# Another set of queue orders, and the second output store on another DMA queue, in a cross-attention and soft-MoE kernel

### What does this kernel compute?

```python
# x [16,112,256], context [16,375,256]; 8 heads of 64; 16 experts of 64 slots, hidden width 512
q, k, v = heads(ln(x) @ Wq), heads(context @ Wk), heads(context @ Wv)
x = x + merge(softmax(q @ k.T * 64**-0.5) @ v) @ Wo + bo
y = ln(ln(x)) * norm_g + norm_b                       # routing input
se = (ln(slot_embeds) * slot_g + slot_b) * scale
logits = einsum('bnd,esd->bnes', y, se)
dispatch = softmax(logits, over tokens)
combine = softmax(logits, over all slots)
slots = einsum('bnd,bnes->besd', y, dispatch)
gate = gelu(slots @ Wg[e] + bg[e])
up = slots @ Wu[e] + bu[e]
eout = (gate * up) @ Wd[e] + bd[e]
out = x + einsum('bns,bso->bno', combine, eout)
```

### What was edited?

It has three parts. The order of the turns, their banks, the engine that moves each one and the order of the operations in all four compute queues are replaced; no arithmetic is added or removed. Beside the copies out of PSUM, two operations change engine: the low halves of the first key weight and of the second context go from GpSimd to VectorE. In ScalarE's queue the third down weight's high part goes from ahead of the copy of slots (1, 1) to behind the third gate, and batch 1's copy of the transposed routing input goes ahead of the second slot maximum in VectorE's. In TensorE's queue the first half of batch 1's output product stands behind its last attended values. The store of `out[1]` is issued from ScalarE's queue in place of SyncE's. The core of the diff:

```diff
@@ -182,29 +182,29 @@
...
     TURNS = (
-        ("k", 0, 0, 4), ("k", 0, 1, 5), ("k", 0, 2, 6), ("k", 0, 3, 7), ("q", 0, 0, 5), ("q", 0, 1, 6),
-        ("k", 1, 1, 5), ("v", 0, 0, 5), ("k", 1, 3, 6), ("k", 1, 2, 7), ("v", 1, 1, 4), ("k", 1, 0, 7),
-        ("v", 0, 2, 5), ("p", 0, 0, 7), ("p", 0, 1, 5), ("v", 0, 1, 4), ("v", 1, 2, 7), ("p", 0, 4, 4),
-        ("p", 0, 3, 7), ("p", 0, 5, 5), ("p", 0, 2, 6), ("v", 1, 0, 4), ("a", 0, 0, 6), ("p", 1, 0, 5),
-        ("p", 1, 1, 4), ("a", 0, 1, 7), ("p", 1, 2, 4), ("p", 1, 5, 5), ("p", 1, 4, 7), ("a", 1, 0, 5),
-        ("p", 1, 3, 7), ("o", 0, 0, 6), ("a", 1, 1, 7), ("e", 0, 1, 6), ("e", 0, 0, 4), ("o", 1, 0, 5),
-        ("x", 0, 0, 6), ("e", 0, 3, 7), ("e", 0, 2, 4), ("x", 1, 0, 4), ("d", 0, 0, 4), ("m", 0, 0, 5),
-        ("d", 0, 1, 7), ("s", 0, 0, 4), ("b", 0, 0, 5), ("s", 0, 1, 6), ("s", 0, 2, 7), ("d", 1, 0, 4),
-        ("s", 0, 3, 5), ("m", 1, 0, 7), ("s", 1, 0, 4), ("s", 1, 1, 5), ("b", 1, 0, 7), ("d", 1, 1, 6),
-        ("s", 1, 2, 6), ("s", 1, 3, 5),
+        ("k", 0, 0, 4), ("k", 0, 1, 5), ("k", 0, 2, 6), ("k", 0, 3, 7), ("q", 0, 0, 5), ("k", 1, 1, 4),
+        ("q", 0, 1, 6), ("k", 1, 2, 4), ("v", 0, 0, 5), ("v", 1, 1, 6), ("k", 1, 3, 7), ("k", 1, 0, 6),
+        ("v", 0, 1, 7), ("p", 0, 1, 4), ("p", 0, 0, 7), ("v", 0, 2, 6), ("v", 1, 2, 5), ("p", 0, 2, 6),
+        ("p", 0, 4, 4), ("p", 0, 5, 5), ("v", 1, 0, 7), ("p", 0, 3, 6), ("a", 0, 0, 4), ("p", 1, 2, 7),
+        ("e", 0, 1, 6), ("p", 1, 1, 4), ("p", 1, 0, 5), ("a", 0, 1, 7), ("a", 1, 0, 7), ("p", 1, 4, 6),
+        ("p", 1, 3, 5), ("p", 1, 5, 7), ("o", 0, 0, 4), ("e", 0, 3, 5), ("a", 1, 1, 7), ("e", 0, 0, 7),
+        ("o", 1, 0, 5), ("x", 0, 0, 4), ("e", 0, 2, 6), ("x", 1, 0, 5), ("d", 0, 0, 5), ("m", 0, 0, 6),
+        ("d", 0, 1, 5), ("s", 0, 0, 4), ("s", 0, 1, 6), ("b", 0, 0, 5), ("s", 0, 2, 7), ("d", 1, 0, 5),
+        ("s", 0, 3, 6), ("m", 1, 0, 7), ("s", 1, 0, 5), ("s", 1, 1, 4), ("b", 1, 0, 7), ("d", 1, 1, 6),
+        ("s", 1, 2, 6), ("s", 1, 3, 4),
     )
...
     ACT_MOVES = (
-        ("k", 0, 3), ("k", 1, 1), ("k", 1, 2), ("v", 1, 1), ("k", 1, 0), ("v", 0, 2), ("p", 0, 0), ("v", 0, 1),
-        ("p", 0, 3), ("p", 1, 0), ("a", 0, 1), ("p", 1, 2), ("p", 1, 5), ("a", 1, 0), ("a", 1, 1), ("e", 0, 1),
-        ("x", 0, 0), ("e", 0, 3), ("e", 0, 2), ("b", 0, 0), ("s", 0, 2), ("d", 1, 0), ("s", 0, 3), ("s", 1, 1),
-        ("d", 1, 1),
+        ("k", 0, 0), ("q", 0, 0), ("k", 1, 1), ("k", 0, 2), ("k", 0, 3), ("k", 1, 3), ("k", 1, 0), ("k", 1, 2),
+        ("v", 0, 1), ("v", 0, 2), ("p", 0, 4), ("v", 1, 0), ("p", 0, 3), ("p", 0, 5), ("p", 1, 0), ("a", 0, 1),
+        ("a", 1, 0), ("p", 1, 4), ("p", 1, 3), ("e", 0, 3), ("e", 0, 0), ("x", 0, 0), ("e", 0, 2), ("d", 0, 1),
+        ("s", 0, 2), ("d", 1, 0), ("s", 0, 0), ("s", 0, 3), ("s", 1, 1),
     )
     DVE_MOVES = (
-        ("k", 0, 0), ("k", 0, 1), ("k", 0, 2), ("q", 0, 0), ("q", 0, 1), ("k", 1, 3), ("v", 0, 0), ("p", 0, 1),
-        ("v", 1, 2), ("p", 0, 4), ("p", 0, 2), ("p", 0, 5), ("v", 1, 0), ("a", 0, 0), ("p", 1, 1), ("p", 1, 4),
-        ("p", 1, 3), ("o", 0, 0), ("e", 0, 0), ("o", 1, 0), ("x", 1, 0), ("d", 0, 0), ("m", 0, 0), ("d", 0, 1),
-        ("s", 0, 0), ("s", 0, 1), ("m", 1, 0), ("s", 1, 0), ("b", 1, 0), ("s", 1, 2), ("s", 1, 3),
+        ("k", 0, 1), ("q", 0, 1), ("v", 1, 1), ("p", 0, 0), ("v", 0, 0), ("p", 0, 1), ("v", 1, 2), ("p", 0, 2),
+        ("a", 0, 0), ("p", 1, 2), ("p", 1, 1), ("e", 0, 1), ("p", 1, 5), ("o", 0, 0), ("a", 1, 1), ("o", 1, 0),
+        ("x", 1, 0), ("d", 0, 0), ("m", 0, 0), ("b", 0, 0), ("s", 0, 1), ("m", 1, 0), ("s", 1, 0), ("b", 1, 0),
+        ("d", 1, 1), ("s", 1, 3), ("s", 1, 2),
     )
...
@@ -301,9 +301,8 @@
...
             load_expert(e)
-        for b in range(B):
-            sp.wait_ge(s_sum, b + 1)
-            sp.dma_start(out[b], acc[:, b, :]).then_inc(s_out, 16)
+        sp.wait_ge(s_sum, 1)
+        sp.dma_start(out[0], acc[:, 0, :]).then_inc(s_out, 16)
         sp.wait_ge(s_out, 16 * B)
...
@@ -577,49 +576,49 @@
...
         project_q(0)
-        project_q(1)
         project_k(1)
...
         scores(0, 1)
+        project_q(1)
+        project_k(2)
         project_v(0, 0)
-        project_k(3)
-        project_k(2)
         scores(0, 2)
...
         scores(0, 3)
+        project_k(3)
         project_k(0)
+        project_v(0, 1)
+        scores(1, 0)
+        transpose_probs(0, 1)
+        transpose_probs(0, 0)
         project_v(0, 2)
-        scores(1, 0)
-        transpose_probs(0, 0)
-        transpose_probs(0, 1)
-        project_v(0, 1)
         scores(1, 1)
         project_v(1, 2)
+        transpose_probs(0, 2)
         scores(1, 2)
         transpose_probs(0, 4)
+        transpose_probs(0, 5)
+        project_v(1, 0)
+        scores(1, 3)
         transpose_probs(0, 3)
-        transpose_probs(0, 5)
-        transpose_probs(0, 2)
-        scores(1, 3)
-        project_v(1, 0)
         attend_values(0, 0)
+        transpose_probs(1, 2)
+        transpose_embeddings(1)
+        transpose_probs(1, 1)
         transpose_probs(1, 0)
-        transpose_probs(1, 1)
         attend_values(0, 1)
-        transpose_probs(1, 2)
-        transpose_probs(1, 5)
-        transpose_probs(1, 4)
         project_out(0, 0)
         attend_values(1, 0)
+        transpose_probs(1, 4)
         transpose_probs(1, 3)
+        transpose_probs(1, 5)
         project_out(0, 1)
+        transpose_embeddings(3)
+        attend_values(1, 1)
         project_out(1, 0)
-        attend_values(1, 1)
-        transpose_embeddings(1)
         transpose_embeddings(0)
...
         transpose_x2(0)
-        transpose_embeddings(3)
         transpose_embeddings(2)
...
@@ -630,8 +629,8 @@
...
         gather_slots(0, 0)
+        gather_slots(0, 1)
         spread_rowmax(0)
-        gather_slots(0, 1)
         gather_slots(0, 2)
...
@@ -653,8 +652,8 @@
...
         down(2)
+        combine(1, 0)
         combine(0, 0)
-        combine(1, 0)
         for e in range(4, E):
...
@@ -793,61 +792,65 @@
...
         key_weight_hi(0)
+        first_context_hi(1)
         key_weight_hi(1)
-        first_context_hi(1)
+        move_keys(0, 0)
         move_x()
...
         weight_hi(WV)
+        move_queries(0)
+        move_keys(1, 1)
+        move_keys(0, 2)
+        exps(0, 0)
         move_keys(0, 3)
-        move_keys(1, 1)
-        exps(0, 0)
         exps(0, 1)
+        exps(0, 2)
+        move_keys(1, 3)
+        move_keys(1, 0)
         move_keys(1, 2)
-        move_values(1, 1)
-        exps(0, 2)
-        move_keys(1, 0)
+        move_values(0, 1)
+        exps(0, 3)
+        exps(1, 0)
         move_values(0, 2)
-        exps(0, 3)
-        move_probs(0, 0)
-        exps(1, 0)
-        move_values(0, 1)
         exps(1, 1)
+        move_probs(0, 4)
+        exps(1, 2)
+        move_values(1, 0)
         move_probs(0, 3)
-        exps(1, 2)
+        move_probs(0, 5)
         exps(1, 3)
-        down_hi(0)
         move_probs(1, 0)
         move_attended(0, 1)
-        move_probs(1, 2)
-        move_probs(1, 5)
+        down_hi(0)
         move_attended(1, 0)
-        move_attended(1, 1)
-        move_embeddings(1)
+        move_probs(1, 4)
+        move_probs(1, 3)
+        move_embeddings(3)
+        move_embeddings(0)
         move_x2(0)
-        move_embeddings(3)
         move_embeddings(2)
...
         dispatch_exps(1, 0)
-        down_hi(1)
+        move_dispatch(0, 1)
         dispatch_exps(1, 1)
-        move_rowmax(0)
         move_slots(0, 2)
         move_dispatch(1, 0)
+        move_slots(0, 0)
         move_slots(0, 3)
         combine_exps(0, 0)
-        down_hi(2)
         move_slots(1, 1)
-        move_dispatch(1, 1)
+        combine_exps(0, 1)
         combine_exps(1, 0)
-        combine_exps(0, 1)
         combine_exps(1, 1)
...
         hidden_gate(1)
+        down_hi(1)
         hidden_hi(1)
+        hidden_gate(2)
+        down_hi(2)
         down_hi(3)
-        hidden_gate(2)
         hidden_hi(2)
...
@@ -859,6 +862,8 @@
...
 
+        act.wait_ge(s_sum, B)
+        act.dma_start(out[1], acc[:, 1, :]).then_inc(s_out, 16)
 
...
@@ -1076,72 +1081,69 @@
...
 
+        key_weight_lo(0)
+        statistics_x()
+        first_context_lo(1)
+        key_weight_lo(1)
+        norm_x()
+        move_keys(0, 1)
+        context_lo(1)
+        weight_lo(WV)
+        pair_max(0, 0)
         ones_row()
-        statistics_x()
-        key_weight_lo(1)
-        first_context_lo(1)
-        norm_x()
-        move_keys(0, 0)
-        move_keys(0, 1)
-        move_keys(0, 2)
-        move_queries(0)
-        weight_lo(WV)
+        embedding_statistics(0)
+        pair_max(0, 1)
         move_queries(1)
-        embedding_statistics(0)
-        pair_max(0, 0)
+        pair_inv(0, 0)
         embedding_statistics(2)
-        pair_max(0, 1)
         embedding_statistics(4)
-        pair_inv(0, 0)
-        move_keys(1, 3)
+        pair_max(0, 2)
         embedding_statistics(6)
-        pair_max(0, 2)
```

(56 more changed lines are left out.)

### What did one profiled run look like?

How to read it: one execution, slowest core, us unless ns; L and a number is a source line. 1 busy time by engine, 2 the same in 40 slices (tenths; PEclk the granted TensorE clock), 3 DMA queues, 4 the chain that set the end, 5 groups by cost and what they waited for, 6 DMA issues and landing times.

```text
span 166.5 us, 3748 instructions; the slowest of 8 cores (163.6 to 166.5 us)
## 1 busy us (share of the span) xinstructions
PE 156.4 (94%) x1174; PEld 137.3 (82%) x1174; DVE 90.5 (54%) x222; ACT 78.9 (47%) x197; POOL 68.2 (41%) x91
## 2 busy tenths in 40 slices
PE   5299999999999969999999999999999999999992
PEld 4259776657988967477999999999999999999991
DVE  0063697558337638963646625767456263554453
ACT  3226165756522558596464435644463446452400
POOL 1263147769821133970041146515634465156000
PEclk9999999999999999999999999999999999999999
DMA  4889999302907880000019799998998998660001
GB/s 52 222 277 232 324 321 346 149 0 49 352 14 230 248 334 15 2 0 0 4 31 351 265 337 285 308 329 248 321 362 287 262 345 325 227 249 0 0 0 55
DMA packets 6578, 32.28 MB, mean 194 GB/s; under 512 B 736, under 2 KB 3392, under 8 KB 4384
## 3 DMA queue, kind: packets, MB, share of 16 engines
q1 hardware_dynamic: 6272, 31.53, 57.6%
q10 hardware_dynamic: 288, 0.52, 1.1%
HBM read 31.82 MB, written 0.23 MB: 193 GB/s over the span
## 4 chain that ended last, share of the span: by engine, by line
PE 90%; DMA 4%; ACT 2%; issue 1%; DVE 1%; DVEq 0%; ACTq 0%
PE banks L504 34%; PE banks L315 8%; PE banks L317 7%; PE banks L316 7%; PE banks L379 4%; PE banks L414 4%; PE banks L566 4%; DMA w_raw<-in_Wk 4%; PE banks L459 3%; PE banks L487 3%; PE banks L340 3%; PE banks L427 3%; PE banks L438 2%; PE banks L363 2%; PE banks L406 1%
## 5 line engine op out<-in xcount | busy, mean ns | idle before, releaser
L504 PEld LDWEIGHTS banks<-slots,weights_raw 128*128 128x128 f32 x512 | 59.1, 192 | 1.4 <-issue 1.0
L504 PE MATMUL banks<-slots,weights_raw 128*128 128x128 f32 x512 | 59.8, 275 | 0.3 <-ACT slots L676 0.3
L1265 POOL TENSOR_TENSOR down_halves<-weights_raw,down_halves 128x512 fp32r<-128x512 f32 x30 | 37.6, 1276 | 48.3 <-ACT down_halves L676 48.3
L1053 DVE SCALAR_TENSOR_TENSOR hidden<-banks,col_in,gate 128x128 f32<-128x128 f32 x64 | 18.0, 345 | 24.4 <-PE banks L504 24.4
L770 ACT ACTIVATE gate<-banks,col_in 128x128 f32<-128x128 f32 x64 | 18.3, 369 | 12.5 <-PE banks L504 12.4
L676 ACT ACTIVATE hidden_hi<-hidden 128x512 fp32r<-128x512 f32 x15 | 9.4, 630 | 29.2 <-DVE hidden L1053 27.0
L315 PE MATMUL banks<-down_halves,hidden_hi 128*128 128x256 f32 x60 | 18.2, 303 | 0.0
L317 PE MATMUL banks<-down_halves,hidden_lo 128*128 128x256 f32 x60 | 16.9, 282 | 0.0
L316 PE MATMUL banks<-down_halves,hidden_hi 128*128 128x256 f32 x60 | 16.9, 282 | 0.0
L866 DVE TENSOR_TENSOR hidden_lo<-hidden,hidden_hi 128x512 fp32r<-128x512 f32 x15 | 10.4, 692 | 10.3 <-ACT hidden_hi L676 10.2
L676 ACT ACTIVATE down_halves<-weights_raw 128x1024 fp32r<-128x1024 f32 x15 | 15.7, 1044 | 0.0
(11 more groups left out here) (122 smaller groups left out, 232.3 us busy)
## 6 DMA issues: line engine op xcount, KB each, us to landing
weights_raw<-in_experts SPq DMA_DIRECT2D x16, 1536.0 KB, 8.9
bd_row<-in_bd SPq DMA_DIRECT2D x16, 128.0 KB, 9.4
se_in<-in_slot_embeds SPq DMA_DIRECT2D x1, 1024.0 KB, 8.3
w_raw<-in_Wk ACTq DMA_DIRECT2D x2, 256.0 KB, 6.4
Wq_s<-in_Wq SPq DMA_DIRECT2D x1, 512.0 KB, 5.3
w_raw<-in_Wv SPq DMA_DIRECT2D x1, 512.0 KB, 5.3
Wo_s<-in_Wo SPq DMA_DIRECT2D x1, 512.0 KB, 8.8
ctxT<-in_ctxT SPq DMA_DIRECT2D x2, 188.0 KB, 5.7
```

The lines of the kernel that those rows point to most:

```text
L504: mm = pe.matmul(dst[:, f * R:f * R + R], wraw[:, e % RING, first:first + P], expert_slots(c, e), start=c == 0, stop=c == DC - 1)
L1053: done = dve.scalar_tensor_tensor(out=hid[:, e % 2, f, :], in0=bank(GATE_UP_BANKS[UP])[:, f * R:f * R + R], scalar=bias_of(e, UP, f), in1= ...
L1265: done = pool.tensor_tensor(wd[:, e % DOWN_RING, 1, part], source, raw(wd[:, e % DOWN_RING, 0, part]), ALU.subtract)
```

### What were the times without the change?

| what | value |
| --- | --- |
| time, median of 3 | 168.63 us (168.59 to 168.69) |
| the profiled execution's own time | 168.22 us |
| its span, slowest core (core 4) | 166.5 us |
| spans of the eight cores | 163.6 to 166.5 us |
| TensorE busy | 156.4 us (94%) |
| VectorE, ScalarE, GpSimd busy | 90.5, 78.9, 68.2 us |
| share of PE in the chain that ended last | 90% |
| granted TensorE clock | 0.997 to 1.000 |

### What was predicted before the run?

TensorE, busy for 94% of the span, was taken to bound the kernel. The terms 0.45 - 0.1 + 0.65 + 0.05 = 1.05 us took 168.63 to about 167.6 us, range 166.8 to 168.8 us.

### Did it help?

The edit hardly moved the run time (+0.4%).

The changed kernel takes 169.33 us (median of 21 runs, 168.34 to 170.31) against 168.59 us (21 runs) before: ratio 1.004, interval 1.0021 to 1.0058. It is slower by 0.74 us; 167.6 us was forecast, and faster. Executions in which one die ran slower at a lower clock are left out of every figure. The profiled execution has spans of 164.7 to 168.2 us over its cores, the slowest is core 1.

A forecast was written before the change was run, and what follows sets the result against it.

The forecast's parts named there:

- can win next to nothing there; it can only open holes: From the first keys to the first half of the routing logits: TensorE hardly waits, so reordering projections and attention gains almost nothing.
- 0.45 us shorter ahead of batch 1's logits: Ahead of batch 1's logits: their input's copy, put before the second slot maximum, starts 0.45 us earlier, shrinking a 1.30 us hole.
- 0.1 us back, as one group of embedding transposes fewer covers a copy: At the copy of batch 0's routing input: one group of embedding transposes fewer covers it, losing 0.1 us.
- 0.65 us ahead of the first expert: At the first expert product: moving a 1.05 us down-weight split from before the copy of slots on ScalarE wins 0.65 us.
- Nothing put down for the first products: At the first key products: the forecast's sum held no term for the changed splits of weights and contexts.
- 0.05 us from the second store: At the end: the second store could issue 0.41 us earlier at best, but its data is ready late, so 0.05 us.
- The way named to the other side: Early stage: ScalarE copies caught behind exponentials or weight splits, two or three 0.6 us holes, giving 169.2 us; slower: chance 0.15.

### Why the forecast of a faster kernel was wrong

The forecast was 167.6 us, 1 us faster; the kernel took 169.33 us, 0.74 us slower (ratio 1.004, 1.0021 to 1.0058). Its sum had four terms: 0.45 us won ahead of batch 1's logits, 0.1 us lost ahead of batch 0's, 0.65 us won ahead of the first expert, 0.05 us from the second store. Of the stage ahead of the routing logits it said that reordering "can win next to nothing there; it can only open holes", and beside the 0.1 us it put nothing down for them. That stage became 1.04 us longer (0.82 us in a second profile of the changed kernel).

**The main cause.** The new order takes from TensorE work that had covered copies and splits on other engines. In three places: the embedding transposes moved away from behind the transposes of batch 0's routing input; two transposed dispatch halves in one PSUM bank; and the splits of the first key products' operands, later on a VectorE that got one more of them. With the transposes, the bank and the order of the splits put back (the extra split stayed on VectorE), the mean span of the cores fell from 166.03 to 165.28 us, level with 165.32 before on that chip. This is the whole net loss in mean span. It is net: ahead of the routing logits that kernel still takes 47.82 us against 47.35 before, and the gains behind them (0.34, 0.14 and 0.12 us, below) pay for it.

What each place costs is read from the stages of the traces. With each alone put back, the first gave 0.27 us and the second 0.28 us. The third is a wait of TensorE ahead of the ninth key product, the first to need the later low halves: from the start of the product before it to its own start 0.26 us pass on a mean of the cores, against 0.06 before, so 0.20 us (0.27 in a second profile). No run took that wait alone away with a clear gain in span. The mean spans share the loss out otherwise: with the bank alone put back 165.37 us, with the transposes alone 165.43, and before 165.27 on that chip. The changed kernel was not run there; elsewhere it had 165.98 and 166.03. So either one alone seems worth over 0.5 us, twice its stage, and that is not explained.

**"0.45 us shorter ahead of batch 1's logits": right in mechanism, and 0.34 us in size.** The copy went ahead of the slot maximum, and the wait fell from 1.30 to 0.96 us in every core. With this reorder alone in the kernel before, the mean span fell by 0.42 us and the ratio was 0.9974 (0.9945 to 1.0002). The estimate overlooked that the copy needs 0.1 us to start after the transposes end.

**"0.1 us back, as one group of embedding transposes fewer covers a copy": the first step that failed, as a size.** TensorE waited 0.54 us for that copy. The forecast gave no working for its 0.1 us. The copy itself ended as the four remaining transposes did; the wait is what follows a copy, 0.53 us between its end and the matmul that reads it. In the trace before, the same interval at the other logits was 0.46 us (59.82 to 60.28 us). The whole tail from the output products to the logits came to 0.62 us more. Putting the transposes back recovered 0.27 us of it, since in their new place they had covered another wait. The remaining 0.35 us was not isolated: the first half of batch 1's output product, which had stood in that place too, was not put back.

**"0.65 us ahead of the first expert": the second step that failed, and the largest of the four terms.** The stretch became 0.14 us longer (12.79 to 12.93). The forecast read the chain of waits, in which a 1.05 us weight split on ScalarE was a link, and took 0.65 us of its removal as time won. But TensorE had been busy beside that chain, and its row ahead of the first expert said so: idle 0.30 us. No more than that was to be had from this wait. And the price of the new order was not looked for: the second dispatch transposes had bank 7 to themselves before, and now bank 5 after the first, a wait of 0.73 us; that they share it can be read from the two tables of turns alone. With a bank of their own the stretch was 12.65 us, 0.14 us under before. How much of that is the removed split was not isolated, as other orders in the stretch changed too.

**Nothing put down for the first products: the third step that failed.** The forecast looked at copies out of PSUM in that stage and not at the splits of weights and contexts, whose order and engine changed too. There lies the 0.20 us wait ahead of the ninth key product.

**"0.05 us from the second store": right in sign, small.** From the last two accumulations to the end the mean of the cores fell from 3.29 to 3.17 us, and it is 3.13 to 3.17 us in the seven other profiles with the second store on ScalarE's queue and 3.26 and 3.29 in the two with both on SyncE's.

**The way named to the other side** gave 169.2 us, near what came, and that is luck. It spoke of a copy on ScalarE caught behind an exponential or a weight split, two or three holes of 0.6 us. There is one such hole, in one core of eight: the first score product waits 0.97 us for the copy of the queries, behind the split of the value weight. That is 0.12 us on a mean of the cores, and a second profile of the changed kernel has none. A score product waits 0.40 us for an exponential in one core of the changed kernel, and as long in one core before.

**Still open.** The time of a run is that of the slowest core and some 1.8 us beside its span, and with the transposes, the bank and the order of the splits put back it stayed at ratio 1.0030 (1.0007 to 1.0052) although the mean span was level with before. With the extra split back on GpSimd as well it was 0.9979 (0.9953 to 1.0005). Whether the late splits make the slowest core slower than the mean of the cores shows was not tested. On a mean of the cores the low halves come 4.2 to 4.6 us after the first key product with VectorE's extra split and 3.6 to 3.9 us without it.

### What carries over to other kernels?

A link of the chain of waits was worth no more here than the idle time of the bounding engine at its end, 0.30 us of 1.05; read that idle time first, and take the link's duration only where it is smaller. When independent work is moved away from between a product and its reader, price the whole round, product's end to copy and copy's end to reader, not the copy alone. And when buffers are handed out anew together with an order, look up for each product who held its buffer last and on which engine that one is copied out: that check needs no profile of the new kernel.

### What did the runs show of the hardware?

TensorE's start at half speed. In the changed kernel, core 5, weight loads of one size (128 by 128) take 0.34 us during the first key products and 0.19 us from 11.71 us on:

```profile
10.01 0.34 PEld L339 LDWEIGHTS banks<-ctxT,w_raw 128*128 128x128 f32 x1 [0.29 <-issue]
...
11.40 0.33 PEld L315 LDWEIGHTS banks<-ctxT_lo,w_halves 128*128 128x128 f32 x1
...
11.71 0.19 PEld L316 LDWEIGHTS banks<-ctxT_hi,w_halves 128*128 128x128 f32 x1
```

The key products show the same: in core 0 of the kernel before they start 0.63 us apart at first, and the last three 0.32 us apart. By this factor of two the clock stood at its 1.2 GHz level first and at 2.4 GHz afterwards, although the profile's row of the granted clock shows full speed from the start. The moment of the change is not fixed: measured from the first key product it came between about 3 and 6 us in the cores of these two kernels. The Trainium skill (TensorE: Matmul & The Clock Gate, What's actually happening) has the throttled clock as the default state, released by activity; the trace agrees by its two levels, 0.63 against 0.32 us. This alone makes the stretch up to the ninth key product differ between cores by some tenths of a microsecond (3.93 to 4.59 us before), as much as one of the terms that were looked for, and it is why these were taken as means over eight cores.

Spans of single cores and the time of the slowest of them scatter by 0.3 us from run to run and more; the mean span of the eight cores over 7 to 32 executions was known to 0.07 to 0.17 us and told differences that the time's median did not.
